# The angles of a graph kernel's second node stage, computed for two blocks of rows at a time

**Profile.** How to read it: one execution, slowest core, us unless ns; L and a number is a source line. 1 busy time by engine, 2 the same in 40 slices (tenths; PEclk the granted TensorE clock), 3 DMA queues, 4 the chain that set the end, 5 groups by cost and what they waited for, 6 DMA issues and landing times.

```text
span 5561.8 us, 97015 instructions
## 1 busy us (share of the span) xinstructions
PE 4125.0 (74%) x19471; PEld 3062.5 (55%) x19471; DVE 4029.2 (72%) x14486; ACT 2297.7 (41%) x4802; POOL 3494.7 (63%) x4409
## 2 busy tenths in 40 slices
PE   1588888888856658878666667787566699997787
PEld 1466666666645554545455544554455555554665
DVE  2588888888869985454588875555688766665998
ACT  0233333333325553333244443333355544443777
POOL 2477777777734447888544447888565677775444
PEclk9677787778778778888755558888777699998999
DMA  5411111111118872222355542222477522223776
GB/s 173 150 35 36 36 36 35 34 35 36 36 53 230 233 203 53 53 54 53 102 165 170 166 132 54 55 55 55 133 213 214 170 59 61 60 61 97 235 235 207
DMA packets 760876, 594.36 MB, mean 107 GB/s; under 512 B 307759, under 2 KB 643135, under 8 KB 760720
## 3 DMA queue, kind: packets, MB, share of 16 engines
q1 hardware_dynamic: 603152, 449.29, 27.9%
q0 software_dynamic: 157568, 143.55, 11.0%
HBM read 361.87 MB, written 245.17 MB: 109 GB/s over the span
## 4 chain that ended last, share of the span: by engine, by line
DVE 34%; PE 20%; issue 16%; POOL 14%; DMA 7%; ACT 4%; SPq 3%; DVEq 1%; POOLq 1%; ACTq 0%
POOL agg L820 6%; PE ps L1142 5%; DVE nbs L1871 5%; DMA agg<-OUT,scid 3%; PE ps L1226 3%; DVE AGN L1818 3%; POOL G L790 3%; PE ps L1252 3%; DVE R L1847 3%; DVE nmv L1878 2%; PE ps L1314 2%; DMA es_in<-in_edge_attr 2%; DVE R L1859 2%; SPq L678 2%; PE ps L1256 2%
## 5 line engine op out<-in xcount | busy, mean ns | idle before, releaser
L820 POOL DMA_INDIRECT agg<-OUT,scid x800 | 1043.0, 1304 | 326.7 <-issue 259.6
L1532 DVE TENSOR_TENSOR PR<-ps,WT 128x500 f32<-128x500 f32 (+1 forms) x500 | 329.8, 676 | 703.8 <-PE ps L1314 683.2
L1371 PE MATMUL ps<-nwm,WT 128*128 128x128 f32 (+1 forms) x3136 | 612.1, 356 | 185.7 <-DVE R L1847 181.6
L1371 PEld LDWEIGHTS ps<-nwm,WT 128*128 128x128 f32 x3136 | 543.0, 251 | 277.9 <-DVE R L1847 233.7
L1252 PE MATMUL ps<-rb,PR 128*125 128x193 f32 (+2 forms) x1600 | 547.3, 430 | 94.8 <-ACT O L1013 43.0
L790 POOL DMA_INDIRECT G<-tab_a,gidx x400 | 516.0, 1290 | 136.1 <-issue 127.6
L790 POOL DMA_INDIRECT Y<-in_x,gidx x300 | 414.3, 1381 | 208.7 <-issue 208.7
L874 POOL TENSOR_TENSOR nrs<-nrs,mhalf 128x4 f32<-128x4 f32 x392 | 411.5, 1050 | 71.8 <-POOL nrs L873 71.8
L1142 PE MATMUL ps<-ident,es_in 125*16 125x125 f32 (+2 forms) x800 | 156.4, 333 | 336.1 <-DMA es_in<-in_edge_attr 331.6
L1871 DVE BATCH_NORM_STATS2 nbs<-R 128x6 f32<-128x160 f32 x1568 | 393.9, 314 | 13.5
L949 ACT ACTIVATE WT<-ps 128x500 f32<-128x500 f32 (+1 forms) x500 | 293.0, 586 | 256.9 <-PE ps L1226 256.9
(11 more groups left out here) (255 smaller groups left out, 10196.0 us busy)
## 6 DMA issues: line engine op xcount, KB each, us to landing
X<-tab_a SPq DMA_DIRECT2D x196, 322.0 KB, 3.6
agg<-zeros SPq DMA_DIRECT2D x24, 1568.0 KB, 19.2
AG<-agg SPq DMA_DIRECT2D x98, 384.0 KB, 3.1
tab_a<-Y SPq DMA_DIRECT2D x100, 322.0 KB, 4.5
AG<-agg SPq DMA_DIRECT2D x98, 328.0 KB, 4.4
AG<-agg SPq DMA_DIRECT2D x98, 324.0 KB, 3.9
AG<-agg SPq DMA_DIRECT2D x98, 322.0 KB, 3.3
X<-tab_b SPq DMA_DIRECT2D x98, 322.0 KB, 4.2
```

The lines of the kernel that those rows point to most:

```text
L820: gp.indirect_dma_start(agg[:, :], bass.IndirectOffsetOnAxis(ap=scid[b][:, j:j + 1], axis=0), OUT[b][:, j, :], None, bounds_check=AROWS - ...
L1371: pe.matmul(NPO[b][:, j // 2, o + 32:o + w], NT[b][:, j * NP:(j + 1) * NP], nwm[l][:, :], start=l < 3, stop=True, skip_group_check=l == 3)
```

**Starting point.**

| | before |
|---|---|
| device time, median of 3 (range) | 5574.11 us (5570.76 to 5581.68) |
| profiled execution: time, span | 5563.64 us, 5561.8 us |
| busy, whole span: TensorE, VectorE, GpSimd, ScalarE | 4125.0, 4029.2, 3494.7, 2297.7 us |
| mean granted clock of TensorE | 0.804 of full speed |
| second node stage, its first to its last block | about 2733 to 3310 us of the span |

**Computes.**

```python
ms, mv = agg[:, :96], agg[:, 96:].reshape(n, 96, 3)
c_s, c_v = _lin(ms, mv, W2_s, W2_v, node_attr)
conv = jnp.concatenate([c_s, c_v.reshape(n, -1)], axis=1)
sc = jnp.concatenate([sc_s, sc_v.reshape(n, -1)], axis=1)
angle = 0.1 * (ms @ W3) * node_attr * (1.0 / np.sqrt(MUL0 + MUL1))
cos, sin = (jnp.cos(angle), jnp.sin(angle))
return cos * sc + sin * conv
...
x = _layernorm(x + _L1_gnn_ref(...), axis=-1)
```

**Patch.** The angles of blocks 2k and 2k+1 are computed in one chain, with tiles twice as wide and a second product for the second block; the chain runs after the `update` of even blocks alone. ScalarE takes the 16 sines of the pair in one operation, at odd blocks. The buffers `angr` and `sc8` are three deep, one for each pair, where they were two deep, one for each block. The semaphores count by two for each operation of the chain, so that the counts for each block stay as they were.

```diff
-    def __init__(self, eng, sems, ph, name, tr, held=None):
+    def __init__(self, eng, sems, ph, name, tr, held=None, by=1):
...
-        self.n += 1
-        ins.then_inc(self.sem, 1)
+        self.n += self.by
+        ins.then_inc(self.sem, self.by)
         self.eng.wait_ge(self.sem, cnt(self.ph, self.name, self.tr, self.n))
...
-        ang = sb("ang", [NP, 2 * T])
-        angk = sb("angk", [NP, 2 * T])
-        angr = pair("angr", [NP, 2 * T])
-        sc8 = pair("sc8", [NP, 2 * T])
+        ang = sb("ang", [NP, 2, 2 * T])
+        angk = sb("angk", [NP, 2, 2 * T])
+        angr = [sb(f"angr{y}", [NP, 2, 2 * T]) for y in range(3)]
+        sc8 = [sb(f"sc8{y}", [NP, 2, 2 * T]) for y in range(3)]
...
                     if l == 1:
-                        gp.tensor_tensor(co[b][:, 0:T], sc8[b][:, T:], att, ALU.mult).then_inc(S["coef_done"], 1)
-                        gp.tensor_tensor(co[b][:, T:], sc8[b][:, 0:T], att, ALU.mult).then_inc(S["co_done"], 1)
+                        sc = sc8[tr.off // 2 % 3][:, tr.off % 2, :]
+                        gp.tensor_tensor(co[b][:, 0:T], sc[:, T:], att, ALU.mult).then_inc(S["coef_done"], 1)
+                        gp.tensor_tensor(co[b][:, T:], sc[:, 0:T], att, ALU.mult).then_inc(S["co_done"], 1)
...
                 def sines(tr):
-                    b = tr.b
-                    ac.wait_ge(S["ang_done"], cnt(ph, "ang_done", tr))
-                    if tr.has(-2, NTRIPS):
-
-                        ac.wait_ge(S["t2_done"], cnt(ph, "t2_done", tr.shift(-2)))
-                    ac.activation(sc8[b][:, :], angr[b][:, :], ACT.Sin).then_inc(S["sin_done"], 1)
+                    y = tr.off // 2 % 3
+                    ac.wait_ge(S["ang_done"], cnt(ph, "ang_done", tr.shift(1)))
+                    if tr.has(-6, NTRIPS):
+
+                        ac.wait_ge(S["t2_done"], cnt(ph, "t2_done", tr.shift(-5)))
+                    ac.activation(sc8[y][:, :, :], angr[y][:, :, :], ACT.Sin).then_inc(S["sin_done"], 2)
...
-                    if l == 1 and tr.has(1, NTRIPS):
+                    if l == 1 and tr.off % 2 == 1 and tr.has(1, NTRIPS):
                         sines(tr.shift(1))
...
                 def angles(tr):
 
-                    b, q = tr.b, tr.m
-                    ve.wait_ge(S4["nlda"][q], node_dma(l, tr, PERA))
-                    ve.wait_ge(S4["nldx"][q], node_dma(l, tr, PERX))
-                    if tr.has(-1, NTRIPS):
+                    y = tr.off // 2 % 3
+                    for k in range(2):
+                        q = tr.shift(k).m
+                        ve.wait_ge(S4["nlda"][q], node_dma(l, tr.shift(k), PERA))
+                        ve.wait_ge(S4["nldx"][q], node_dma(l, tr.shift(k), PERX))
+                    if tr.has(-2, NTRIPS):
                         ve.wait_ge(S["ang_done"], cnt(ph, "ang_done", tr.shift(-1)))
-                    c = Chain(ve, S, ph, "d_norm", tr)
-                    c.step(ve.tensor_tensor(ang[:, 0:T], AG[q][:, :, F], X[q][:, :, ATTR], ALU.mult))
-                    c.step(ve.tensor_scalar(ang[:, T:], ang[:, 0:T], HALF_PI, None, ALU.add))
-                    c.step(ve.tensor_scalar(angk[:, :], ang[:, :], INV_2PI, MAGIC, ALU.mult, ALU.add))
-                    c.step(ve.tensor_scalar(angk[:, :], angk[:, :], -MAGIC, None, ALU.add))
+                    c = Chain(ve, S, ph, "d_norm", tr, by=2)
+                    for k in range(2):
+                        q = tr.shift(k).m
+                        ins = ve.tensor_tensor(ang[:, k, 0:T], AG[q][:, :, F], X[q][:, :, ATTR], ALU.mult)
+                    c.step(ins)
+                    c.step(ve.tensor_scalar(ang[:, :, T:], ang[:, :, 0:T], HALF_PI, None, ALU.add))
+                    c.step(ve.tensor_scalar(angk[:, :, :], ang[:, :, :], INV_2PI, MAGIC, ALU.mult, ALU.add))
+                    c.step(ve.tensor_scalar(angk[:, :, :], angk[:, :, :], -MAGIC, None, ALU.add))
                     for part in TWO_PI:
-                        c.step(ve.scalar_tensor_tensor(ang[:, :], angk[:, :], -part, ang[:, :],
+                        c.step(ve.scalar_tensor_tensor(ang[:, :, :], angk[:, :, :], -part, ang[:, :, :],
                                                        op0=ALU.mult, op1=ALU.add))
-                    if tr.has(-2, NTRIPS):
-
-                        ve.wait_ge(S["sin_done"], cnt(ph, "sin_done", tr.shift(-2)))
-                    ve.tensor_scalar(angr[b][:, :], ang[:, :], PI, -PI, ALU.min, ALU.max)\
-                      .then_inc(S["ang_done"], 1)
-                    c.end()
+                    if tr.has(-6, NTRIPS):
+
+                        ve.wait_ge(S["sin_done"], cnt(ph, "sin_done", tr.shift(-5)))
+                    ve.tensor_scalar(angr[y][:, :, :], ang[:, :, :], PI, -PI, ALU.min, ALU.max)\
+                      .then_inc(S["ang_done"], 2)
...
                     coefs(Trip(0, 0))
-                    coefs(Trip(0, 1))
+                    if l == 2:
+                        coefs(Trip(0, 1))
...
-                    if l in (1, 2) and tr.has(2, NTRIPS):
+                    if (l == 2 or l == 1 and tr.off % 2 == 0) and tr.has(2, NTRIPS):
                         coefs(tr.shift(2))
```

More of the change, by code:

```diff
@@ L203 @@
 class Chain:
-    def __init__(self, eng, sems, ph, name, tr, held=None):
+    def __init__(self, eng, sems, ph, name, tr, held=None, by=1):
         self.eng, self.sem, self.ph, self.name, self.tr, self.n = eng, sems[name], ph, name, tr, 0
-        self.held = held
+        self.held, self.by = held, by
     def step(self, ins):
-        self.n += 1
-        ins.then_inc(self.sem, 1)
+        self.n += self.by
+        ins.then_inc(self.sem, self.by)
         self.eng.wait_ge(self.sem, cnt(self.ph, self.name, self.tr, self.n))
```

**After the run.** The kernel now needs 0.68% less time.

The changed kernel takes 5536.28 us (median of 4 runs, 5528.55 to 5542.35); the kernel before, measured beside it, 5573.66 us (median of 4). The ratio is 0.9932, with a 95% interval of 0.9919 to 0.9945: 37 us less, and not the 62 us that were forecast. The time lies 2 us above the range that was given, 5494 to 5534 us. The execution profiled has a span of 5526.8 us, against 5561.8 us before.

A forecast was written before the change was run, and what follows sets the result against it. The prediction took VectorE to bound the second node stage, at 5.77 us a block. A pair saves 1.51 - 0.2 = 1.3 us, and 48 x 1.3 = 62 us off 5574 us gives 5512 us, range 5494 to 5534.

The forecast's parts named there:

- what a pair adds: Second node stage, angle chain: second product 0.07 us, seven wider operations 0.01 us each, two load waits 0 to 0.1; together about 0.2.
- The rest of the sum: Second node stage: one pass of 1.51 us serves two blocks, saving 1.3 us a pair, 62 us for 48 pairs.
- VectorE set the pace: Second node stage: VectorE is busy 260 of 300 us and waits for nobody; a block takes 5.77 us.
- width is nearly free: Angle chain: small operations cost per instruction, 170 ns for 4 columns, 172 for 8; 16 should stay near 0.18 us.
- a chain for two blocks can spare most of a chain: Angle chain on VectorE: one pass of 1.51 us serves two blocks, and a pair saves 1.3 us.
- The feared way out: Blocks without angles cannot follow at 4.26 us, saved time returns as waits, kernel stays at 5574 us; same 0.05.

**Why the prediction was wrong, and what of it held.**

**The main cause.** The pair's chain raises its semaphore by two at each step, so that the counts for each block stay as they were. An operation that raises by two has its wait in an instruction of its own ahead of it, which in the kernel before was part of the operation, and so it starts 0.106 us after the end of the step before it and not 0.035 us. With the pairing kept and the chain's semaphore raised by one, the kernel took 5519.58 us, ratio 0.9895 (0.9873 to 0.9918) to the kernel before; with the raise by two, as the change has it, 5536.28 us, ratio 0.9932 (0.9919 to 0.9945). In the traces the stage took 606.9 us before, 568.1 us with the change, and 547.2 us with the change and a raise by one: 20.8 of the 59.7 us that the pairing saved with a raise by one were given back by the raise by two, most of the 25 us by which the forecast gain was missed. In the kernel before, raising that one semaphore by two and changing nothing else cost 5621.73 against 5574.81 us, ratio 1.0088 (1.0069 to 1.0107).

**The step that failed: what a pair adds.** The prediction allowed about 0.07 us for a second product, some 0.01 us for each of the seven wider operations and up to 0.1 us for two more load waits, about 0.2 us for a pair in all; so a gain of 1.3 us a pair and 62 us in sum. It measured about 0.76 us. The prediction priced the operations by their length, and their length did stay (175 ns for 16 columns, 172 for 8); it put the raise by two at nothing. The chain took 2.17 us for a pair against 1.51 for a block, 0.66 us more. Of this the raise by two made 0.44 us, by the run with a raise by one, whose chain took 1.73 us. In what is left, 0.22 us, the second product took about 0.1 us, and the last step, which writes the reduced angles, started about 0.09 us later than before; it raises the semaphore for ScalarE by two and has its waits ahead of it too, but no run tried it with a raise by one. To the 0.66 us comes the start: from the statistics' last operations to the first product it took 0.37 us in one pair and 0.46 us in the next, where it had taken 0.30 to 0.36 us, about 0.1 us more; the two further load waits stand there. So a pair saved 1.51 - 0.76 = 0.75 us, and 49 pairs 37 us. The measured medians are 37.4 us apart.

**The rest of the sum held.** With the raise by one the pair's chain took 0.22 us more than one block's, and with the 0.1 us at its start a pair saves about 1.2 us, 58 us in all; the trace of that run has 59.7 us less in the stage, and the medians are 55.2 us apart, close to the 62 us of the prediction. That VectorE set the pace, that width is nearly free, and that a chain for two blocks can spare most of a chain, were right.

**The feared way out did not happen.** The prediction's strongest argument against a gain was that a block without angles could not follow in 4.26 us, and that the time saved would come back as waits on the coefficients, on TensorE's product or on loads. It followed in 4.25 us. In 200 us of the stage VectorE waited 2.0 us for TensorE's product, and not at all for coefficients or loads that the profile shows.

**How it could have been read.** The diff said that the count would go up by two, and no row of the kernel before had a raise above one on a chain of VectorE, so its price could not be read there. The Trainium skill bears on it in "Trainium Kernel Development and Optimization", section Key Constraints: "compute semaphores by 1". It gives no price for another count; the runs here show that raises by two and four do work, and that each adds about 0.07 us ahead of the operation that makes the raise, in a dependent chain on VectorE. The Trainium skill's "Perfetto Trace Analysis", in its account of a DVE or Act instruction (VectorE or ScalarE), puts the reported end of an operation where the engine pushes its semaphore update, and the update's spreading behind it. The traces agree that what passes between two steps lies outside their lengths: an operation took 172 ns with either raise, and the gap ahead of it grew from 0.035 to 0.106 us. That a raise by two itself spreads more slowly is not what they show: with one block to a chain and a raise by two, the chain's last step, which is released by such a raise but itself raises by one, still started after 0.035 us. Whether an operation on this chip could carry both its wait and a raise above one, no run shows.

**What to carry to other kernels.**

In a chain of small dependent operations the time from start to start counts, and the wait between two steps is part of it. Merging two chains saved about 1.2 of 1.51 us a pair where each step raised its semaphore by one, and 0.75 us with a raise by two. Where one instruction now stands for two blocks and has to wait itself, count by pairs and change the expected values, rather than raise by two. That holds for the last operation of the chain too, whose raise by two is read by another engine: it started about 0.09 us later here, a price that the trace shows and that no run took back.

A stage that runs faster while the engine that sets its pace shows less busy time has got gaps, and the idle column ahead of the operations shows where. Where no releaser is named for such a gap, look at the sequencer's instructions between the two operations.

**What was not expected of the hardware.**

- On VectorE a step that waits on the semaphore of the step before it started 0.035 us after that one's end when it raised its own semaphore by one, and 0.106 us after it when it raised it by two; with a raise by four the steps were as far apart as with two (0.27 to 0.28 us).
- The difference is a wait instruction of its own (21 ns, with issue time before and behind it) ahead of a step that raises by more than one: with one block to a chain and a raise by two the line of the chain's wait has 588 of them for 98 chains, in the kernel before none.
- The number of columns hardly matters at this size: 172 ns for 8 columns and 175 ns for 16.
